# Column sums of two weight matrices by a chain of accumulating transfers

### What does this kernel compute?

```python
def _layernorm(x, axis=-1, eps=1e-05):
    m = jnp.mean(x, axis=axis, keepdims=True)
    v = jnp.var(x, axis=axis, keepdims=True)
    return (x - m) / jnp.sqrt(v + eps)

# x (2, 2048, 2048) f32, H = 2048, D = 512, 64 experts of rank 8, top 16
xn = _layernorm(x)
q, k, v = split(xn @ Wqkv + bqkv)                   # D columns each, one head
attn = (softmax(q @ k.T * D ** -0.5) @ v) @ Wo + bo
scores = (xn @ Wq_w.T) @ keys.T                     # 64 experts
gate = top 16 of scores, softmax over them, spread over 64
z = (xn @ A_w.T).reshape(..., 64, 8) * gate[..., None]
out = x + attn + (z.reshape(..., 512) @ B_w.T) * 2.0
```

### What was edited?

The sums in w_acc are no longer made by GpSimd from the raw buffers. GpSimd issues transfers from HBM: a plain one of weight unit 0 into w_acc, then seven more of 512 KB each that add to what lies there. Each is issued when the one before has landed. When the eighth has landed GpSimd folds the halves, then it does the same for the adapter weights. SyncE no longer waits for GpSimd before it loads a raw buffer again. The weights are thus read twice from HBM, once into raw and once into w_acc.

```diff
--- before.py
+++ after.py
@@ -170,6 +170,7 @@
 
         s_first_in, s_first_hi, s_first_lo = [sem(f"s_first_in{m}") for m in range(2)], sem("s_first_hi"), sem("s_first_lo")
         s_warm = sem("s_warm")
+        s_wsum_in = [sem(f"s_wsum_in{i}") for i in range(2)]
         s_hi, s_lo, s_used = sem("s_hi"), sem("s_lo"), sem("s_used")
         s_const, s_bo = sem("s_const"), sem("s_bo")
         s_wk = [sem(f"s_wk{d}") for d in range(DT)]
@@ -266,10 +267,6 @@
             first = 6 + 4 * (j % 2)
             return s_raw[:, first:first + 4, :].rearrange("p k w -> p (k w)")
 
-        def summed(kind, m):
-
-            return m + 1 + (CT // 2 + 1 if kind == "a" else 0)
-
         def raw_of(n):
             unit = UNITS[n]
             if unit[0] == "wk":
@@ -307,9 +304,6 @@
             for n, unit in enumerate(UNITS):
                 if unit[0] != "wk":
                     wait(sp, s_lo, n - RAW + 1)
-                    before = UNITS[n - RAW] if n >= RAW else ("", 0)
-                    if before[0] in ("wq", "a"):
-                        sp.wait_ge(s_wacc, summed(*before))
                     if n >= 2:
                         sp.dma_start(slot(raw, n), source(unit)).then_inc(s_raw_in[n % RAW], 16)
                 if n == 0:
@@ -349,21 +343,16 @@
             masks.link(nc.gpsimd.affine_select(out=ident[:], in_=ident[:], compare_op=ALU.not_equal, fill=1.0, base=0,
                                                pattern=[[-1, P]], channel_multiplier=1))
 
-            for i in range(CT):
-                kind, m = ("wq", i) if i < CT // 2 else ("a", i - CT // 2)
-                n = NUMBER[kind, m]
-                acc = w_acc[:, i // (CT // 2), :]
-                pool.wait_ge(s_raw_in[n % RAW], 16 * landed(n))
-                if n == 1:
-                    pool.wait_ge(s_first_in[1], 16)
-                if m == 0:
-                    nc.gpsimd.tensor_copy(acc, slot(raw, n)).then_inc(s_wacc, 1)
-                else:
-                    pool.wait_ge(s_wacc, summed(kind, m - 1))
-                    nc.gpsimd.tensor_tensor(acc, acc, slot(raw, n), ALU.add).then_inc(s_wacc, 1)
-                if m == CT // 2 - 1:
-                    pool.wait_ge(s_wacc, summed(kind, m))
-                    nc.gpsimd.tensor_tensor(acc[:, 0:W], acc[:, 0:W], acc[:, W:], ALU.add).then_inc(s_wacc, 1)
+            for which, source_u in enumerate((wq_u, a_u)):
+                acc = w_acc[:, which, :]
+                for m in range(CT // 2):
+                    if m == 0:
+                        pool.dma_start(acc, source_u[0]).then_inc(s_wsum_in[which], 16)
+                    else:
+                        pool.wait_ge(s_wsum_in[which], 16 * m)
+                        pool.dma_start(acc, source_u[m], accum_op=ALU.add).then_inc(s_wsum_in[which], 16)
+                pool.wait_ge(s_wsum_in[which], 16 * (CT // 2))
+                nc.gpsimd.tensor_tensor(acc[:, 0:W], acc[:, 0:W], acc[:, W:], ALU.add).then_inc(s_wacc, 1)
             used(pool, "wk", CT // 4 - 1, DT // 2 - 1)
 
             masks.link(nc.gpsimd.memset(spread[:], 1.0))
@@ -575,7 +564,7 @@
 
             def column_sums(which, bank):
 
-                pe.wait_ge(s_wacc, (which + 1) * (CT // 2 + 1))
+                pe.wait_ge(s_wacc, which + 1)
                 for d in range(DT):
                     mm = pe.matmul(psum[:, bank, 2 * d:2 * d + 2], w_acc[:, which, cols(d)], ones[:, 0:2],
                                    start=True, stop=True)
```

### Where does the old version spend its time?

One profiled execution on the slowest core, in us unless ns is written; L12 is line 12 of the kernel. 1 busy time (PEld: TensorE's weight loads), 2 busy tenths in 40 slices (PEclk: granted clock), 3 DMA queues, 4 the chain that ended last, 5 costly groups with the idle time before them and its releaser, 6 DMA issues.

```text
span 680.7 us, 6934 instructions; the slowest of 8 cores (669.1 to 680.7 us)
## 1 busy us (share of the span) xinstructions
PE 660.7 (97%) x2805; PEld 534.9 (79%) x2805; DVE 355.3 (52%) x446; ACT 230.7 (34%) x285; POOL 70.8 (10%) x46
## 2 busy tenths in 40 slices
PE   6999889999999999999999979999999999999997
PEld 4778668788888877788888858888888888888886
DVE  5793883586345643425333999523645222255632
ACT  3332354565343551132111665222413222153110
POOL 3434223000100000000000554000000000000000
PEclk7899988899998899999999978999999999999999
DMA  7957679011617742332326623532223333320513
GB/s 221 325 194 240 194 239 325 1 62 63 220 58 250 285 176 62 89 129 65 121 62 205 228 63 101 176 95 92 63 94 123 93 92 103 114 93 32 183 64 123
DMA packets 25823, 93.91 MB, mean 138 GB/s; under 512 B 3136, under 2 KB 3264, under 8 KB 23232
## 3 DMA queue, kind: packets, MB, share of 16 engines
q1 hardware_dynamic: 25504, 92.43, 41.9%
q0 software_dynamic: 288, 1.05, 0.6%
HBM read 89.27 MB, written 4.19 MB: 137 GB/s over the span
## 4 chain that ended last, share of the span: by engine, by line
PE 88%; DVE 8%; issue 2%; DMA 1%; ACT 0%; SPq 0%; DVEq 0%
PE psum L539 29%; PE psum L540 28%; PE psum L541 28%; DVE lo L784 3%; DVE p_lo L919 1%; DMA raw<-wq_u 1%; DVE s_raw L914 1%; PE psum L572 1%; DVE res L928 1%; DVE moments L795 1%; PE psum L682 1%; PE psum L633 1%; DVE q_lo L962 0%; DVE q_raw L852 0%; ACT hi L409 0%
## 5 line engine op out<-in xcount | busy, mean ns | idle before, releaser
L409 ACT ACTIVATE hi<-raw 128x1024 fp32r<-128x1024 f32 x86 | 88.6, 1055 | 198.9 <-PE psum L541 155.3
L784 DVE TENSOR_TENSOR lo<-raw,hi 128x1024 fp32r<-128x1024 f32 x86 | 114.8, 1356 | 63.6 <-ACT hi L409 63.5
L539 PE MATMUL psum<-p_hi,hi 128*128 128x512 f32 x256 | 101.9, 398 | 3.7 <-DVE lo L781 2.0
L539 PE MATMUL psum<-g_hi,hi 128*128 128x512 f32 x256 | 102.7, 401 | 0.0
L541 PE MATMUL psum<-g_hi,lo 128*128 128x512 f32 x256 | 102.2, 399 | 0.0
L540 PE MATMUL psum<-g_lo,hi 128*128 128x512 f32 x256 | 102.1, 399 | 0.0
L540 PE MATMUL psum<-p_lo,hi 128*128 128x512 f32 x256 | 101.8, 398 | 0.0
L541 PE MATMUL psum<-p_hi,lo 128*128 128x512 f32 x256 | 101.7, 397 | 0.0
L781 DVE SCALAR_TENSOR_TENSOR lo<-raw,neg_mean,hi 128x1024 fp32r<-128x1024 f32 x32 | 45.9, 1439 | 78.9 <-ACT hi L407 78.9
L407 ACT ACTIVATE hi<-raw,neg_mean 128x1024 fp32r<-128x1024 f32 x32 | 36.6, 1149 | 96.5 <-PE psum L541 96.5
L539 PE MATMUL psum<-hi 128*128 128x512 f32 x128 | 55.0, 430 | 11.2 <-DVE lo L784 7.3
(11 more groups left out here) (164 smaller groups left out, 887.1 us busy)
## 6 DMA issues: line engine op xcount, KB each, us to landing
raw<-xT_u SPq DMA_DIRECT2D x32, 512.0 KB, 4.6
raw<-x SPq DMA_DIRECT2D x32, 512.0 KB, 3.9
rows<-x SPq DMA_DIRECT2D x8, 1024.0 KB, 10.6
s_raw<-x SPq DMA_DIRECT2D x8, 1024.0 KB, 7.1
raw<-xq_u SPq DMA_DIRECT2D x15, 512.0 KB, 5.3
wk_raw<-wkT SPq DMA_DIRECT2D x4, 1024.0 KB, 8.5
raw<-a_u SPq DMA_DIRECT2D x8, 512.0 KB, 6.2
raw<-b_u SPq DMA_DIRECT2D x8, 512.0 KB, 4.1
```

What stands on the lines that cost most here:

```text
L409: nc.scalar.activation(target, raw_of(n), ACT.Copy).then_inc(s_hi, 1)
L539: pe.matmul(psum[:, bank, :], sh, mh, start=first, stop=False)
L784: nc.vector.tensor_tensor(low, raw_of(n), high.bitcast(F32), ALU.subtract).then_inc(s_lo, 1)
```

### What were the times without the change?

| what | value |
|---|---|
| time, median of 3 | 684.16 us (681.12 to 685.32) |
| the profiled execution | 682.38 us, span of its slowest core 680.7 us |
| TensorE busy | 660.7 us (97%) |
| VectorE, ScalarE, GpSimd busy | 355.3, 230.7, 70.8 us |
| chain that ended last | PE 88%, DVE 8%, issue 2%, DMA 1% |
| first 135 us: TensorE waited for the low parts (L784) | 7.3 us in 5 waits, the longest 3.4 |
| L784, lo of one unit, mean over the kernel | 1356 ns |
| L784, mean in the first 125 us (30 of them) | 1606 ns; one at 84.91 us took 1.22 us, the one at 80.90 us 2.88 us |
| SyncE waited for w_acc in the first 170 us | 2.0 us in 2 waits |

### Faster or slower?

New time over old: 1.0383, so slower.

The kernel with the change takes 707.89 us (median of 9 runs) against 684.74 us for the kernel before (10 runs, taken beside it): ratio 1.0383, 95% interval 1.0358 to 1.0408. The ratio, some 26 us, compares the runs in which no half of the chip was slowed; the two medians take in slower runs too and differ by 23 us.

The account below looks back on a forecast made before the run. The prediction took TensorE, held up by VectorE, to bound the first 131 us. It summed -6 (VectorE freed) +4 (wait for the second sum) +4 (raw units delayed) = +2 us, giving 686 us, range 675 to 708.

Parts of the forecast that it names:

- the relief of VectorE: In the first 131 us, removing fourteen GpSimd additions frees VectorE, which holds up TensorE: counted as -6 us.
- The wait for the sums: TensorE, at the second column sum at 125 us, waits until the second chain ends near 129: +4 us.
- the price of one link: Each 512 KB transfer of the two chains into w_acc takes 7.5 to 8.5 us with issue and wait.
- the reading of the target: An adding transfer into w_acc also reads what lies there; included in the 7.5 to 8.5 us a transfer.
- the strongest case against: Chain transfers take 10 us each, sums are ready near 82 and 162 us, TensorE waits some 30: 708 to 714 us.
- both deadlines: TensorE wants the first sum at 68.7 us, the second by 130.6, and stands still if one is late.
- the delay of the raw units: In 17 to 34 us, 1 to 2 MB more on nearly full DMA delay raw units 3 to 6 us: +4 us.
- Traffic and relief together: The -6 us from VectorE's freed time and the +4 us from later raw loads, without TensorE's wait for sums.

### Why was the prediction wrong?

The prediction was 686 us, within 1% of the kernel before, with that class and "slower by over 1%" given the same chance, 0.38. The kernel took 707.89 us against 684.74, ratio 1.0383 (1.0358 to 1.0408).

**The main cause.** TensorE reaches the column sums and stands still there, because the chain of transfers that makes them ends too late. On the slowest core GpSimd folds the second sum at 149 us; TensorE comes for it at 137 us and waits 13.3 us, after 2.2 us at the first sum. Over the eight cores the two waits are 15.1 to 23.1 us together. With TensorE waiting for neither chain, but all the traffic in place, 16.6 of 23.7 us went away on cores 0 to 3 of one chip (706.3 us against 722.9 with the change and 699.2 before). The other 7 us are what the extra traffic costs less what the relief of VectorE gives.

**The wait for the sums was mis-sized; that is the step that failed.** The prediction added up -6 us (VectorE's relief), +4 us (TensorE waits for the second sum) and +4 us (the traffic delays the raw units). The second term was 15.5 us on the slowest core. It came from the price of one link, a 512 KB transfer of the chain from issue to issue: 7.5 to 8.5 us were taken, worked out from a transfer of GpSimd in a quiet stretch (4.7 us) and one of SyncE in this stage (6.4 us), with an allowance for the reading of the target. So the two sums were to be ready near 68 and 129 us. They were ready at 80.3 and 150.2 us. A link of the first chain took 9.6 us (9.0 to 10.2 on the eight cores), one of the second 8.6 (7.7 to 8.7): the price was wrong above all in the first chain, which runs in the busiest stretch. A slip in the sum added to it. Eight links of 8 us and the fold, from 68 us on, end at 133 us and not at 129. Of the 21 us by which the second sum missed its forecast, 12 are the first chain's, 5 the second's and 4 the slip. Each link waits for the one before, and the second chain for the first, sixteen in a row, so every error of the price counts sixteen times.

**What a link's time depends on.** It is mostly SyncE's traffic beside it, not its own bytes. With each chain cut to a single plain transfer, that transfer still landed after 8.0 to 11.6 us on cores 0 to 3, though the chains brought next to no traffic of their own. Links cut to a quarter, 128 KB, landed after 8.2 to 8.7 us in the median, and came 3.4 us apart once SyncE had stopped; that kernel was 1.0097 of the one before, and TensorE waited 8.7 us for the second sum. With full links, the last two of the change, in a quiet stretch, came 5.6 and 5.3 us apart. The Trainium skill says, in "DMA: Bandwidth & Descriptors", section "Issuing engines are not separate DMA queues", that transfers of all issuing engines run on the same 16 DMA engines and interleave. The trace agrees: beside the whole chains SyncE's unchanged transfers of query weights landed after 10.1 to 11.3 us, beside one link of each after 9.1 to 9.7 (one chip, cores 0 to 3). Not all of their lateness is the chains', since in the kernel before they took 6.4 us; the rest is not explained here.

**The nearness of the strongest case against is in part luck.** The prediction had seen both deadlines and that the first was only just met, and gave 708 to 714 us if a link took 10 us. In that case TensorE was to wait some 30 us. It waited 15.5 on the slowest core, since the links were shorter than 10 us and since TensorE itself came later: for the first sum at 78.3 us, where that core read it at 69.4 before, and for the second at 137 us instead of 127. By the time it read the second sum this core was 23.3 us behind, at the end 25.7. After the stop its matmuls went at half the clock, 0.43 us apart instead of 0.23, from 152 to 158 us; by these rows that is about 3 us.

**Adding costs more than was thought, as a part of the same wait.** With plain copies in place of the seven additions of each chain the kernel was 10.0 us faster than the change on cores 0 to 3 of one chip, still 13.7 us slower than before; TensorE still waited 3.3 to 6.6 us for the second sum, instead of 11.8 to 16.7 for both. On one core of that chip a link took 9.2 us in the mean of both chains with additions and 8.3 with plain copies. GpSimd takes 0.87 us to issue an adding transfer, 0.53 us for a plain one, and the DMA engines' time a MB is 1.7 times as long (3.4% against 2.0% of 150 us; the adding kernel was the one in which TensorE did not wait). The chain made the sum late with plain copies as well.

**Right: the relief, and its size.** The prediction counted 6 us for it, as VectorE's. With the chains cut to one link each, which leaves the relief and nearly none of the traffic, the kernel took 0.9912 of the time before (0.9883 to 0.9940), 5.9 us less. Low parts took 1606 ns in the mean of the first 125 us before and 1215 ns after. That run also leaves out SyncE's wait for GpSimd, 2.0 us before, so how much of the 5.9 us is VectorE's is not shown. The Trainium skill, "SBUF — State Buffer", section "Who interferes with whom", has it that a VectorE instruction with two SBUF inputs contends with a GpSimd instruction that reads SBUF; the two means agree.

**Too small: the delay of the raw units.** The prediction counted 4 us (3 to 6) for the traffic in the way of SyncE's loads. It cost 7.6 us (1.0025 against 0.9912 on one chip). The rows of x came after 17.4 us instead of 10.6; VectorE waited for them, and TensorE was busy only 12 of 17 us in 34 to 51 us, at a granted clock of 0.69. Traffic and relief together, forecast at -2 us, came to +1.7 us on that chip and to +7.1 on the chip of the 16.6 us above; why the two differ is not shown.

**The lateness could not simply be moved.** With the two chains side by side both sums were ready by 90 us and TensorE waited for neither, but the kernel still took 1.024 of the time before (single runs, the change 1.036 on that chip; on cores 0 to 3 over all runs 15 and 24 us more than before): with the doubled traffic early on TensorE waited 18 us for low parts, against 6.7 in the change. Not measured is whether fewer, larger links would meet both deadlines.

### What carries over to other kernels?

Price a new transfer at the landing time that it will have among the present ones, not at what it has in a quiet stretch; where transfers wait for one another, multiply the error of one by their number before giving a likeliest time. GpSimd's additions, made in the shadow of the loads, cost about 6 us here; the serial chain of transfers in their place, whose end TensorE awaits in its program, cost some 30 (the 24 to 26 us lost and the 6 gained). To find what such a change costs, cut the work out, then the wait out, on one chip. Here the parts come from two chips: -6 us of relief and +8 us of traffic on one, +17 us of standstill on the other, where relief and traffic together were +7.

### What did the hardware show that was not expected?

- A transfer of 128 KB from GpSimd took about as long as one of 512 KB (8.2 and 8.7 us to landing in the two chains, against 9.3 and 8.7) while SyncE kept the DMA engines loaded. When it did not, they were 3.4 and 5.3 us apart.
- A transfer that adds to its target took the DMA engines 1.7 times as long a MB as a plain one, and GpSimd 0.87 us instead of 0.53 to issue; in a quiet stretch the last adding links were 5.3 us apart, the last plain ones 3.5 to 3.7 us.
- GpSimd's adding of 128x1024 elements, 2.4 us each, lengthened VectorE's subtractions by a third in the mean; ended, together with SyncE's wait for it, it gave 6 us back in a kernel in which TensorE was busy 97% of the time.
